# A graph network layer: source rows added by matmul, and one edge tile in sixteen fed by column copies in place of gathers

## The diff under test

The hidden layer of the nodes is also kept, transposed, in SBUF (`nT`, 64 partitions x 12500). In 8 of the 25 units of a round (`SPECIAL`) the last of the five tiles isn't gathered: its 128 source columns are copied from `nT` one by one into `colbuf`, 53 by VectorE and 75 by ScalarE, at node numbers loaded into registers from lists that the host lays out in chunks and the sync engine brings in. The work is spread evenly over the round and runs four units ahead. The source rows are added in PSUM by TensorE: an identity matrix times the gathered rows, and, for a special tile, `colbuf` times the folded weight. VectorE's addition is gone, ScalarE's Silu reads `p_pre`, and the slot of a gather is freed by TensorE. To make room, `dst_ring`, `win_from` and some scratch share memory with others, and in the node update the reciprocal works in PSUM.

```diff
+SPECIAL = [2, 5, 8, 11, 14, 17, 20, 23]
+COLS = dict(vector=53, scalar=75)
+COLBUF = 4
+LEADIN = 4
+HALF_AT = 13
+LIST_AT = (21, 8)
+LOAD = 32
...
+    shared = sb("shared", [P, N], F32)
+    nT, upper = shared[0:H, :], shared[H:P, :]
...
+                first, _, _ = pair_of[k]
+                for g in range(gs):
+                    last = eng.activation(nT[:, first + g * n:first + (g + 1) * n], p_hid[g * H:(g + 1) * H, k % 2, 0:n],
+                                          ACT.Silu, bias=b_n1[g * H:(g + 1) * H, :])
+                last.then_inc(s_nt, 1)
...
+    def copied_columns(eng, who, copy, chunk):
+
+        first, last = by(who, chunk), by(who, chunk + 1)
+        _, nodes = nc.values_load_multi_w_load_instructions(
+            lists[who][:, chunk, 0:last - first], engines=[eng.engine], min_val=0, max_val=N - 1,
+            skip_runtime_bounds_check_because="an edge's source is a node")
+        of = [nT[:, ds(node, 1)] for node in nodes]
+        for j in range(last - first):
+            if j % 3 == 0:
+                for ap in of[j:j + 3]:
+                    eng.lower_ap(ap)
+            special, at = divmod(first + j, COLS[who])
+            at += COLS["vector"] if who == "scalar" else 0
+            end = copy(colbuf[:, special % COLBUF, at:at + 1], of[j])
+        return end
...
         return eng.matmul(p_pre[:, i % 2, k * H:(k + 1) * H], comb[:, i % 2, k * P:(k + 1) * P],
-                          wa_ring[:, i % RING, :], start=True, stop=True)
+                          wa_ring[:, i % RING, :], start=k == 0, stop=False)
+
+    def source_term(eng, i, slot):
+
+        n = len(gathered(i))
+        last = eng.matmul(p_pre[:, i % 2, 0:n * H], ident[:, :],
+                          b_ring[:, slot, 0:n, :].rearrange("p k n -> p (k n)"), start=False, stop=n == TILES)
+        if i in SPECIAL:
+            last = eng.matmul(p_pre[:, i % 2, n * H:(n + 1) * H], colbuf[:, SPECIAL.index(i) % COLBUF, :],
+                              w_ab[0:H, H:2 * H], start=False, stop=True)
+        return last
...
-    def add_src(eng, i, slot):
-        return eng.tensor_tensor(pre[:, i % 2, :, :],
-                                 p_pre[:, i % 2, 0:TILES * H].rearrange("p (k n) -> p k n", n=H),
-                                 b_ring[:, slot, :, :], ALU.add)
-
-    def scalar_message(eng, i):
-        return eng.activation(msg[:, i % 2, :, 0:H], pre[:, i % 2, :, :], ACT.Silu)
+    def scalar_message(eng, i, of):
+        return eng.activation(msg[:, i % 2, :, 0:H], of, ACT.Silu)
...
             if u >= BLAG:
-                wait_alone(eng, pre_ok, u - BLAG + 1)
-            for k in range(TILES):
+                wait_alone(eng, pre_mm, u - BLAG + 1)
+            for k in gathered(i):
...
-            last.then_inc(pre_mm, 1)
+            last.then_inc(second_mm, 1)
             if i + 2 < ROUND:
                 hidden_mm(eng, r, i + 2)
             if i >= 1:
-                eng.wait_ge(msg_ok, r * ROUND + i)
+                eng.wait_ge(msg_ok, done - 1)
                 window_sums(eng, i - 1).then_inc(sum_mm, 1)
+            wait_alone(eng, b_in[b_slot(i)], b_value(r, i))
+            if i in SPECIAL:
+                for who in COLS:
+                    wait_alone(eng, col_ok[who], cols_value(who, r, i))
+            source_term(eng, i, b_slot(i)).then_inc(pre_mm, 1)
...
-            eng.wait_ge(pre_ok, r * ROUND + i + 1)
-            scalar_message(eng, i).then_inc(msg_ok, 1)
+            if i in (0, HALF_AT):
+                wait_alone(eng, list_in[i // HALF_AT], 32 * r + 32)
+            copied_columns(eng, "scalar", eng.copy, i + LEADIN).then_inc(col_ok["scalar"], 1)
+            eng.wait_ge(pre_mm, r * ROUND + i + 1)
+            scalar_message(eng, i, p_pre[:, i % 2, 0:TILES * H].rearrange("p (k n) -> p k n", n=H)).then_inc(msg_ok, 1)
...
         for i in range(ROUND):
+            if i == 1:
+                wait_alone(eng, second_mm, r * ROUND + 1 + LEAD)
             if i + 1 < ROUND:
                 front(i + 1)
-            wait_alone(eng, b_in[b_slot(i)], b_value(r, i))
-            eng.wait_ge(pre_mm, r * ROUND + i + 1 + LEAD)
-            add_src(eng, i, b_slot(i)).then_inc(pre_ok, 1)
+            if i in (0, HALF_AT):
+                wait_alone(eng, list_in[i // HALF_AT], 32 * r + 32)
+            copied_columns(eng, "vector", eng.tensor_copy, i + LEADIN).then_inc(col_ok["vector"], 1)
             if i >= 1:
                 add_sums(i - 1)
```

More of the change, by code:

```diff
@@ L74, in program @@
     dst = sb("dst", [P, E // P], I32)
+    shared = sb("shared", [P, N], F32)
+    nT, upper = shared[0:H, :], shared[H:P, :]
     src = sb("src", [P, E // P], I32)
     win_start = sb("win_start", [1, UNITS], I32)
-    win_from = sb("win_from", [P, UNITS], F32)
     flags = sb("flags", [1, 2], I32)
@@ L103, in program @@
     e_ring = sb("e_ring", [P, sum(CHUNKS[:2]), HALF], F32)
-    dst_ring = sb("dst_ring", [P, sum(CHUNKS[:2]), UE], I32)
+    in_ring = sum(CHUNKS[:2]) * UE
+    dst_ring = upper[:, 0:in_ring].bitcast(I32).rearrange("p (s c) -> p s c", c=UE)
+    win_from = upper[:, in_ring:in_ring + UNITS]
+    lists = {who: sb("columns_for_" + who, [1, LEADIN + ROUND, LOAD], I32) for who in COLS}
+    colbuf = sb("colbuf", [H, COLBUF, P], F32)
+    ident = sb("ident", [P, P], F32)
     b_ring = sb("b_ring", [P, BRING, TILES, H], F32)
@@ L108, in program @@
     comb = sb("comb", [P, 2, UE], F32)
-    pre = sb("pre", [P, 2, TILES, H], F32)
     msg = sb("msg", [P, 2, TILES, 2 * H], F32)
@@ L119, in program @@
     pad = sb("pad", [W, H], F32)
-    startf = sb("startf", [1, UNITS], F32)
-    ahead = sb("ahead", [1, UNITS], F32)
-    must = sb("must", [1, LEAD + ROUNDS * ROUND], F32)
+    rows = e_ring[0:1, :, :].rearrange("p s c -> p (s c)")
+    startf, ahead = rows[:, 0:UNITS], rows[:, UNITS:2 * UNITS]
+    must = rows[:, 2 * UNITS:2 * UNITS + LEAD + ROUNDS * ROUND]
     spread = sb("spread", [P, 2], F32)
@@ L130, in program @@
     dst_f = sb("dst_f", [P, TILES], F32)
-    a_rows = sb("a_rows", [P, TILES, H], F32)
+    a_rows = work[:, 0:TILES * H].rearrange("p (k n) -> p k n", n=H)
     iota_k = sb("iota_k", [P, W], F32)
@@ L140, in program @@
     u_x = piece_of_work(1, GP, True)
-    inv = piece_of_work(2, H)
     mean = piece_of_work(3, H + 1)
@@ L144, in program @@
     y = piece_of_work(5, GP, True)
-    z = piece_of_work(6, GP, True)
     o = piece_of_work(7, GP, True)
@@ L158, in program @@
     p_last = ps("p_last", [P, BANK])
-    p_up, p_down = p_last[0:H, 0:GN], p_last[0:GP, :]
+    p_up, p_inv, p_down = p_last[0:H, 0:GN], p_last[0:H, 0:GN], p_last[0:GP, :]
+    z = p_down.rearrange("p (j n) -> p j n", n=D)
     p_const = ps("p_const", [P, BANK])
@@ L200, in program @@
     b_in = [sem(f"b_in{i}") for i in range(BRING)]
+    list_in = [sem(f"column_list_in{i}") for i in range(2)]
+    lead_in = sem("first_columns_in")
+    s_nt = sem("nodes_kept")
+    col_ok = dict(vector=sem("columns_by_vector"), scalar=sem("columns_by_scalar"))
+    second_mm = sem("second_mm")
     hid_mm = sem("hid_mm")
@@ L204, in program @@
     pre_mm = sem("pre_mm")
-    pre_ok = sem("pre_ok")
     msg_ok = sem("msg_ok")
@@ L216, in program, with by @@
                   (vecs[:, 2:3], a["msg_b2"].unsqueeze(1))]
+    def by(who, units):
+        return COLS[who] * len(SPECIAL) * units // ROUND
+    assert sum(COLS.values()) == P and len(SPECIAL) % COLBUF == 0
+    assert all(by(who, k + 1) - by(who, k) <= LOAD for who in COLS for k in range(ROUND))
     EARLY = BLAG
@@ L320, in node_hidden @@
             if k >= 2:
-                eng.wait_ge(s_n1, k - 1)
+                eng.wait_ge(s_nt, k - 1)
             for g in range(gs):
@@ L402, in window_spread @@
             for at, c, bank in spans:
-                last = eng.tensor_copy(win_from[H:P, at:at + c], bank[H:P, 0:c])
+                last = eng.tensor_copy(win_from[:, at:at + c], bank[H:P, 0:c])
         def constants():
@@ L408, in constants @@
             eng.wait_ge(s_local, len(pieces))
+            eng.tensor_scalar(ident[:, 0:W], iota[:, :], float(-H), iota_p[:, :], ALU.add, ALU.is_equal)
+            eng.tensor_scalar(ident[:, W:P], iota[:, :], iota_p[:, :], None, ALU.is_equal)
             eng.tensor_copy(p_iota, iota[:, :])
@@ L490, in wait_alone, with window_start @@
         eng.sem_inc(marks[str(eng.engine)], 1)
+    def window_start(eng, u):
+        _, (start,) = nc.values_load_multi_w_load_instructions(
+            win_start[0:1, ds(u, 1)], engines=[eng.engine], min_val=0, max_val=N - 1,
+            skip_runtime_bounds_check_because="an edge's destination is a node")
+        return start
     def chunk_of(i):
@@ L507, in b_slot, with gathered, cols_value, choose @@
         return i % BLAG if i < ROUND - 1 else BLAG
+    def gathered(i):
+        return [k for k in range(TILES) if not (i in SPECIAL and k == TILES - 1)]
     def b_value(r, i):
[L511 to L514, removed]
```

(98 more changed lines are left out.)

## The computation

```
x = layernorm(x + gnn(x, edge_index, edge_attr))          # gnn:
h_nodes = mlp2(x, node_W1, node_b1, node_W2, node_b2)      # mlp2(h) = silu(h @ W1 + b1) @ W2 + b2
h_edges = mlp2(edge_attr, edge_W1, edge_b1, edge_W2, edge_b2)
msg_in = concatenate([h_nodes[dst], h_nodes[src], h_edges])
msgs = mlp2(msg_in, msg_W1, msg_b1, msg_W2, msg_b2)
agg = segment_sum(msgs, dst) / maximum(counts, 1)
upd = mlp2(concatenate([x, agg]), upd_W1, upd_b1, upd_W2, upd_b2)
out = layernorm(x + upd) * ln_g + ln_b
```

## Baseline

| | |
|---|---|
| time, median of 3 (lowest to highest) | 5522.03 us (5516.37 to 5530.79) |
| profiled execution, its own time | 5515.26 us |
| its span | 5513.4 us |
| TensorE matmul busy | 3581.8 us (65%) |
| GpSimd busy | 2988.8 us (54%) |
| VectorE busy | 1685.3 us (31%) |
| ScalarE busy | 971.0 us (18%) |
| mean granted TensorE clock | 0.507 |

### Its profile

One profiled execution on the slowest core, in us unless ns is written; L12 is line 12 of the kernel. 1 busy time (PEld: TensorE's weight loads), 2 busy tenths in 40 slices (PEclk: granted clock), 3 DMA queues, 4 the chain that ended last, 5 costly groups with the idle time before them and its releaser, 6 DMA issues. The chain is left out here.

```text
span 5513.4 us, 57025 instructions
## 1 busy us (share of the span) xinstructions
PE 3581.8 (65%) x14324; PEld 3180.4 (58%) x14324; DVE 1685.3 (31%) x3956; ACT 971.0 (18%) x1914; POOL 2988.8 (54%) x3148
## 2 busy tenths in 40 slices
PE   4765666666666656657666666666666666666666
PEld 2655655656566655656655555556555655655555
DVE  2232323323323323223233233233232332332323
ACT  1211111111111111111111111111111111111111
POOL 5655555555555555555555555555555555555552
PEclk6555555555555555555555555555555555555555
DMA  5323233233233222322332332223322323322231
GB/s 154 73 55 67 62 66 63 55 65 64 62 68 62 58 63 61 66 62 63 64 65 57 66 63 63 58 60 66 66 59 57 64 64 66 64 63 57 61 64 38
DMA packets 265732, 355.04 MB, mean 64 GB/s; under 512 B 110320, under 2 KB 197111, under 8 KB 255678
## 3 DMA queue, kind: packets, MB, share of 16 engines
q1 hardware_dynamic: 162844, 245.55, 19.8%
q0 software_dynamic: 101024, 105.82, 10.2%
q10 hardware_dynamic: 1666, 1.95, 0.1%
HBM read 340.22 MB, written 12.82 MB: 64 GB/s over the span
## 5 line engine op out<-in xcount | busy, mean ns | idle before, releaser
L602 POOL DMA_INDIRECT b_ring<-b_table,src x3125 | 2966.4, 949 | 2416.7 <-DVE pre L554 1505.7
L544 PE MATMUL p_pre<-wa_ring,comb 128*128 128x64 f32 x6250 | 1464.7, 422 | 1589.5 <-DVE comb L662 1519.6
L544 PEld LDWEIGHTS p_pre<-wa_ring,comb 128*128 128x128 f32 x6250 | 1401.3, 332 | 1693.1 <-issue 1640.8
L549 PEld LDWEIGHTS p_sum<-hot_ring,msg 128*128 128x128 f32 x6250 | 1471.9, 333 | 381.2 <-issue 296.5
L549 PE MATMUL p_sum<-hot_ring,msg 128*128 128x64 f32 x6250 | 1412.0, 412 | 144.9 <-issue 94.0
L559 ACT ACTIVATE msg<-pre 128x320 f32<-128x320 f32 x625 | 293.4, 470 | 3853.4 <-DVE pre L554 2833.4
L671 DVE TENSOR_TENSOR agg<-agg,p_sum 128x64 f32 x625 | 137.1, 219 | 2612.7 <-remote 1984.2
L611 PE MATMUL p_hid<-e_ring,w_e 128*128 128x320 f32 x1250 | 856.1, 792 | 17.3 <-DMA e_ring<-in_edgeT 10.3
L565 ACT ACTIVATE comb<-p_hid,b_e 64x320 f32<-64x320 f32 x1250 | 653.2, 523 | 605.7 <-remote 482.4
L554 DVE TENSOR_TENSOR pre<-p_pre,b_ring 128x320 f32<-128x320 f32 x625 | 307.4, 492 | 886.0 <-remote 512.9
L662 DVE SCALAR_TENSOR_TENSOR comb<-dst_ring,win_from,p_const 64x640 f32<-64x640 int32 x625 | 554.0, 886 | 21.4 <-DMA dst_ring<-in_dst_row 11.3
(11 more groups left out here) (92 smaller groups left out, 360.2 us busy)
## 6 DMA issues: line engine op xcount, KB each, us to landing
e_ring<-in_edgeT SPq DMA_DIRECT2D x250, 320.0 KB
dst_ring<-in_dst_row SPq DMA_DIRECT2D x125, 640.0 KB
b_ring<-b_table,src POOLq DMA_INDIRECT x3125
e_ring<-in_edgeT SPq DMA_DIRECT2D x50, 400.0 KB
dst_ring<-in_dst_row SPq DMA_DIRECT2D x25, 800.0 KB
wa_ring<-a_table SPq DMA_DIRECT2D x625, 16.0 KB
work<-in_xT SPq DMA_DIRECT2D x25, 250.0 KB
work<-in_x SPq DMA_DIRECT2D x25, 250.0 KB
```

The costliest lines, as they stand in the source:

```text
L544: return eng.matmul(p_pre[:, i % 2, k * H:(k + 1) * H], comb[:, i % 2, k * P:(k + 1) * P], wa_ring[:, i % RING, :], start=True, stop=True)
L549: last = eng.matmul(p_sum[:, i % 2, 0:W], msg[:, i % 2, k, :], hot_ring[:, i % HOTS, k, :], start=k == 0, stop=k == TILES - 1)
L602: eng.indirect_dma_start(b_ring[:, b_slot(i), k, :], None, b_table, bass.IndirectOffsetOnAxis(ap=src[:, u * TILES + k:u * TILES + k + 1], ...
```

## Timing with the edit

Change in run time: -6.8%.

The kernel after takes 5148.55 us (median of 8, 5137.58 to 5166.68) against 5526.65 us (8 runs of the kernel before beside it): a ratio of 0.9317, 95% interval 0.9301 to 0.9334, 6.8% faster. The prediction had 6020 us, slower.

A forecast was written before the change was run, and what follows sets the result against it. The prediction took a round of waits among TensorE, VectorE and GpSimd, not one full engine, to bound the loop. It summed 5522 + 500 us of TensorE's added work, gathers and copies adding nothing, to 6022 us; predicted 6020, range 5240 to 6900 us.

The forecast's parts named there:

- the three waits: Steady loop: TensorE 1520 us for VectorE's one-hot tile, VectorE 1984 us before its window sum, GpSimd 1506 us for VectorE's addition.
- VectorE's register load standing still: Before VectorE's window sum: its 1984 us wait is the register load stalling while edge transfers land; the change keeps it.
- TensorE's added work: TensorE: identity products 856 us plus special tiles 55 us; about 500 of 911 us reach the time, the rest hidden.
- The dropped gathers: GpSimd: 200 gathers fewer at 949 + 316 ns, 253 us, hidden in its 1506 us of waiting.
- The column copies: 15000 on ScalarE, 2445 us, and 10600 on VectorE, 1728 us, at 163 ns each; they fit if register loads cost little.
- a stall at the loads there: ScalarE: register loads now stand before the message and are expected to stall as VectorE's does; no size given.
- The strongest way to the other side: Gathers set the pace between stalls and VectorE, freed of the addition, no longer holds slots: 253 us off, 5270 us.

The follow-up runs named there:

- matmul addition alone: The kernel after with all 125 tiles of a round gathered and no column lists, loads or copies; the identity product adds all source rows: 5025.9 us, ratio 0.9031.

## Looking back

### Why the prediction was wrong

**The main cause of the outcome.** Some 6 us into a row of gathers that GpSimd issues one behind the other (a stream), what TensorE signals to the other engines begins to arrive late, in the kernel before mostly about 3 us after the stream's last gather: of 190 window sums that fell due (TensorE's sum and VectorE's instruction before both over) later than 6 us into a stream 171 were over 1 us late, of 180 that fell due sooner one was. Before the change GpSimd waited only for VectorE's addition, which let it run 18.4 us (three units) at a time; VectorE then stood up to 14 us at its window sum, and TensorE behind it. The matmul addition makes GpSimd wait for TensorE's own signal, streams get shorter, and the long delays go. Two kernels that keep the addition on VectorE and all gathers, and only add a wait of GpSimd, show it:

| kernel | us | ratio | median stream, us | sums over 5 us late, us in all | sums over 10 us late |
|---|---|---|---|---|---|
| before | 5526.65 | 1 | 18.4 | 1886 | 131 |
| before, GpSimd also waits for TensorE's second layer | 5085.92 | 0.9157 | 12.2 | 1259 | 49 |
| before, GpSimd also waits for the landing of every second unit's gathers | 5024.53 | 0.9058 | 12.2 | 1008 | 12 |
| matmul addition alone | 5025.9 | 0.9031 | 12.3 | 903 | 1 |
| matmul addition and landing wait | 5119.03 | 0.9203 | 12.2 | 1103 | 17 |
| after | 5148.55 | 0.9317 | 5.9 | 29 | 0 |

With the matmul addition alone GpSimd stops mostly because the signal is late: in 245 of 316 pauses TensorE's addition had ended, by its record, before GpSimd stopped. In the whole change that is so in 143 of 423 pauses. In the other 280, 1109 us in all, TensorE hadn't done the addition yet, so there GpSimd waited for work and not for a late signal. The table also shows that fewer late sums don't make the faster kernel by themselves: the kernel after has the fewest and is behind four others; it also pays for the copies.

**What bounds the loop.** The prediction read the three waits as a round of waits with no full engine. That holds. But it put the wait before the window sum, 1984 us, down to VectorE's register load standing still under the edge transfers. That step failed, and the misses below follow from it in part. The load takes 305 ns in the median and 1265 ns at its longest, and VectorE waits behind it, for TensorE's signal. With the edge transfers cut to one unit's columns the kernel before still took 5372.87 us (0.9666) and the wait was still 1588 us.

**TensorE's added work.** The size was right: 911 us forecast, 788 + 133 = 921 us measured. The term of the sum that failed is the one that let a bit over half of it, 500 us, through to the time. In its place the matmul addition alone, with 828 us of added products, took 536 us off (ratio 0.9031). TensorE stood idle for over 1900 us before, 1520 us of them waiting for the one-hot tile; with the matmul addition alone that wait is 253 us. TensorE was busy 65% of the span before and 82% after.

**The dropped gathers.** The prediction took their 253 us as hidden, because GpSimd waited 1506 us for VectorE. That step failed too: leaving them out alone took the kernel before to 5164.64 us (0.9273), 2.0 us for each, and beside the matmul addition they were worth 222 us. A wait of the issuing engine was no proof that its work was free. That a gather less shortens the stalls of the others fits the late sums (1886 us before, 1573 us without these gathers), but no run shows it by itself.

**The column copies.** They had no term in the sum. They keep the engines busy for less than was reckoned at 163 ns each (1544 us on ScalarE and 850 us on VectorE, forecast 2445 and 1728), but without them and their loads the kernel after took 4804.15 us: they cost 380 us by ratios, 344 us by the times. In the order of the instructions they stand before the message on ScalarE and before the window sum on VectorE. The forecast named the place on ScalarE and expected a stall at the loads there; whether the loads or the copies cost the time wasn't tried apart.

**The strongest way to the other side**, 5270 us, counted the 253 us of the gathers alone. The kernel went below it. Beside the matmul addition and without the copies the gathers measured 222 us, so the size was near. It lacked the 536 us of the matmul addition and the 380 us that the copies give back; that 5270 us lies within 2.4% of the measured time is luck, as these two cancel in part.

**The clock.** The mean granted TensorE clock rose from 0.507 to 0.535: a few stretches ran at 2.4 GHz, as from 2533.50 to 2537.50 us of the kernel after (granted clock 1.00), where TensorE had no idle time. It isn't the main cause: the two kernels with only a wait more on GpSimd gained 8.4% and 9.4% with the mean at 0.506. What the higher clock is worth in the kernel after wasn't measured by itself.

**Left open.** Which part of the chip holds TensorE's signals back isn't shown. A trace has starts of TensorE's instructions and modelled ends, so whether the signal is late or the last matmul itself can't be told apart with certainty; that signals of VectorE and ScalarE show no such delay only says that it lies on TensorE's side. Nor is it known what sets the 6 us: in the five kernels with shorter streams in the table between 41 (of 327, the matmul addition alone) and 112 (of 367, the kernel after) of the sums that fell due within 6 us were over 1 us late too. The matmul addition brings 70 us more than the wait for TensorE's second layer and also hides 828 us of products; how much of that is VectorE no longer standing between TensorE and the message wasn't measured by itself. And which length of stream is best wasn't tried.

### What to carry to other kernels

When a wait ends on an unknown releaser, line its end up with what every other engine does, GpSimd's DMA issue too, before giving it a cause: an end that comes a fixed time after another engine stops is a lead that one added wait can test. Where an engine issues small indirect DMAs ahead into a ring as far as the ring allows, it is worth a try to let it pause: here a wait on TensorE's own signal, or on a landing, made the kernel before 8.4% and 9.4% faster though it adds waits, and the same landing wait on top of the matmul addition cost nearly 2%. And a part of a change that looks like its price (here the matmul addition) can be its gain, while the part meant as the gain (copies for gathers) gives back more than it brings: 380 us against 222 us.

### What the runs showed of the hardware that was not expected

- TensorE's signals and GpSimd's gathers: delays of up to 14.4 us between the end of a window sum's record and VectorE's start, in 151 of 167 cases ended in a pause of GpSimd, 2.99 to 3.24 us (middle half) after its last gather. They befall sums that fall due over 6 us into a stream (171 of 190 over 1 us late; 1 of 180 sooner). The Trainium skill, SBUF — State Buffer, Who interferes with whom, describes a lock of the port pair that VectorE and GpSimd share, and says of TensorE and ScalarE: "PE and ACT never wait on anyone." Nothing here suggests that lock: VectorE's additions took 490 to 493 ns each, during streams and outside them, and what VectorE signals is on time. The delay is on TensorE's side; whether TensorE itself waits or only its signal is late isn't shown.
- The register loads. Rows of the kernel after (ns, shortest, median, longest), one load instruction per unit for 24 node numbers on ScalarE, 17 on VectorE:

```profile
L565 ACTq TENSOR_LOAD <-columns_for_scalar x629: 1472/1492/3124, 75.0 to 5103.6; - x158
L565 DVEq TENSOR_LOAD <-columns_for_vector x629: 5/1343/2517, 75.1 to 5102.3; - x158
```

  That is 62 and 79 ns for a number. The Trainium skill, Runtime: NRT & Kernel Launch, section Instruction fetch mechanics, gives about 200 ns for a register even in bulk. From these lists in SBUF it was a third of that, and the load of a single number in the kernel before took 305 ns.
- The column copies overlap. ScalarE's timeline after:

```profile
2534.26 2.32 ACT L575 COPY colbuf<-shared 64x1 f32 x24 [0.38 <-issue]
```

  24 copies in 2.32 us are 97 ns each, where the mean of one is 187 ns; VectorE's 17 take 1.30 us in such a row, 76 ns each, where the mean is 138 ns.
